# Expert products as plain fp32 matmuls on unsplit rows, with weights loaded straight to their place

**Profiler page.** The page is one execution under the profiler, slowest core; times in us unless marked ns, Lnnn a source line. Parts: engine busy times, 40 slices in busy tenths (PEclk is TensorE's granted clock), DMA queues, the critical chain, the costliest instruction groups (busy, mean ns, idle before and its releaser), DMA issues.

```text
span 568.4 us, 9681 instructions
## 1 busy us (share of the span) xinstructions
PE 454.2 (80%) x3080; PEld 372.0 (65%) x3080; DVE 403.1 (71%) x1061; ACT 201.7 (35%) x469; POOL 182.8 (32%) x171
## 2 busy tenths in 40 slices
PE   5599999999999996188883699998995646888910
PEld 5467766766676996177773588886895546777800
DVE  6979888988997764856636657768855686666642
ACT  3233132213223641044431245563834413444400
POOL 4905101110110162175027112121168527441063
PEclk9799999999999997579987699999899557999965
DMA  8201220222122051045254033400056304443243
GB/s 284 90 11 65 74 75 0 74 74 77 52 72 100 10 169 37 11 120 153 81 156 135 28 100 116 143 23 30 1 167 196 101 15 115 137 130 97 82 114 111
DMA packets 27428, 51.53 MB, mean 91 GB/s; under 512 B 5184, under 2 KB 16832, under 8 KB 27392
## 3 DMA queue, kind: packets, MB, share of 16 engines
q1 hardware_dynamic: 23264, 39.79, 21.1%
q0 software_dynamic: 4128, 11.28, 7.4%
HBM read 40.83 MB, written 10.22 MB: 90 GB/s over the span
## 4 chain that ended last, share of the span: by engine, by line
PE 52%; DVE 18%; issue 15%; POOL 7%; DMA 4%; ACT 3%; SPq 0%; POOLq 0%; ACTq 0%; DVEq 0%
PE ps L527 12%; PE ps L528 10%; PE ps L529 10%; PE ps L679 8%; POOL qc L507 4%; POOL probs L470 2%; PE ps L575 2%; PE ps L627 2%; DVE hid L1473 2%; DVE silu L1468 2%; DMA qc<-expert_rows,slot_i 2%; ACT silu L1087 2%; PE ps L548 1%; PE ps L585 1%; PE ps L797 1%
## 5 line engine op out<-in xcount | busy, mean ns | idle before, releaser
L470 POOL TENSOR_TENSOR probs<-probs,rowrec 128x512 f32<-128x512 f32 x28 | 28.6, 1042 | 160.7 <-DVE rowrec L1257 160.7
L491 POOL DMA_INDIRECT qb<-stream_rows,gather_rows x54 | 51.2, 948 | 67.5 <-DVE gather_rows L1426 35.9
L527 PE MATMUL ps<-big,ring_hi 128*128 x162 | 53.3, 329 | 19.0 <-DVE hid L1473 11.5
L929 ACT ACTIVATE big<-ps 128x512 fp32r<-128x512 f32 (+3 forms) x80 | 41.4, 560 | 60.7 <-PE ps L585 53.9
L1219 DVE TENSOR_TENSOR big<-ps,big 128x512 fp32r<-128x512 f32 (+3 forms) x80 | 47.3, 632 | 21.1 <-ACT big L929 20.9
L527 PE MATMUL ps<-xs_hi,A_hi 128*128 128x512 f32 x128 | 53.2, 416 | 5.1 <-DVE xs_lo L1210 5.1
L527 PE MATMUL ps<-big 128*128 128x256 f32 (+3 forms) x172 | 52.9, 308 | 0.0
L528 PE MATMUL ps<-big 128*128 128x256 f32 (+3 forms) x172 | 52.4, 305 | 0.0
L529 PE MATMUL ps<-big 128*128 128x256 f32 (+3 forms) x172 | 52.3, 304 | 0.0
L527 PEld LDWEIGHTS ps<-big,ring_hi 128*128 128x128 f32 x162 | 31.9, 197 | 31.0 <-issue 30.9
L528 PE MATMUL ps<-xs_lo,A_hi 128*128 128x512 f32 x128 | 51.2, 400 | 0.0
(11 more groups left out here) (156 smaller groups left out, 1112.9 us busy)
## 6 DMA issues: line engine op xcount, KB each, us to landing
WF<-ffn SPq DMA_DIRECT2D x18, 384.0 KB, 3.3
expert_rows<-qs SPq DMA_DIRECT2D x54, 128.0 KB, 1.8
W<-attn SPq DMA_DIRECT2D x8, 704.0 KB, 4.1
W<-attn SPq DMA_DIRECT2D x8, 672.0 KB, 4.1
W<-attn SPq DMA_DIRECT2D x16, 320.0 KB, 4.4
G<-ffn SPq DMA_DIRECT2D x7, 384.0 KB, 3.7
stream_rows<-qb SPq DMA_DIRECT2D x16, 128.0 KB, 2.3
X<-x SPq DMA_DIRECT2D x4, 256.0 KB, 4.6
```

What stands on the lines that cost most here:

```text
L470: nc.gpsimd.tensor_tensor(part, part, rowrec[:, 4 * h:4 * h + 4, :].unsqueeze(3).to_broadcast([P, 4, 2, L]), ALU.mult).then_inc(s.p, 1)
L491: nc.gpsimd.indirect_dma_start(XG[:, u, :], None, rows_d[n], bass.IndirectOffsetOnAxis(gather_rows[:, b:b + 1], 0)).then_inc(xg_landed[u], 16)
L527: nc.tensor.matmul(dst, lhs[0], rhs[0], start=start, stop=False)
L929: return nc.scalar.activation(dst, src, ACT.Copy)
```

**Starting point.**

| what | value |
|---|---|
| time, median of 3 (lowest, highest) | 568.59 us (566.81, 569.2) |
| the profiled execution: time, span | 570.22 us, 568.4 us |
| TensorE matmul / weight load busy | 454.2 us (80%) / 372.0 us (65%) |
| VectorE, ScalarE, GpSimd busy | 403.1 us (71%), 201.7 us (35%), 182.8 us (32%) |
| mean granted TensorE clock | 0.891 |
| DMA moved | 51.53 MB, mean 91 GB/s |

**Computes.**

```python
x = x + tanh(g_xattn[0]) * L0_xattn(layernorm(x), ctx, ...)
x = x + tanh(g_ffn[0])   * L0_ffn(layernorm(x), router, gate_up, down)
x = x + tanh(g_xattn[1]) * L1_xattn(layernorm(x), ctx, ...)
x = x + tanh(g_ffn[1])   * L1_ffn(layernorm(x), Wr, bias, Wg, Wu, Wd, sWg, sWu, sWd)

# L1_ffn (L0_ffn is the same without bias and shared expert, 8 experts)
probs = softmax(xt @ Wr.T + bias)
topk_val, topk_idx = top_k(probs, 2)
w = topk_val / (sum(topk_val) + 1e-9)
g = einsum('th,ehi->tei', xt, Wg)
u = einsum('th,ehi->tei', xt, Wu)
y = einsum('tei,eih->teh', silu(g) * u, Wd)          # h = 256, i = 128
routed = einsum('tke,tk,teh->th', one_hot(topk_idx), w, y)
shared = silu(xt @ sWg) * (xt @ sWu) @ sWd
return routed + shared
```

**Patch.** Rows and hidden values stay fp32 in one ring instead of two, and every expert product is one fp32 matmul in place of three fp32r matmuls. With that go the upper and lower parts of rows, hidden values, weights and, ahead of the second expert stage, of the layer norm's output. Each expert's weights are loaded by one DMA straight to their place in the memory that `big` covers (a second tile name, `experts_s`, for the same memory, of fp32 type); a load waits for the attention to be through with that place, and TensorE waits for groups of loads. The read of the next block's expert place into a register moves from ahead of a block's gate and up products to behind those of the block before it. All block outputs are copied by VectorE (before: odd ones; ScalarE the even ones), into G instead of half of qs.

```diff
+GROUPS = ((0, 3, 6, 8), (0, 1, 6, 11, 17))
...
+        with nc.sbuf_tensor("experts_s", [P, N0 + 2 * HP * DM], F32) as experts_s:
+            pass
         big = sb("big", [P, N0 + 2 * HP * DM], F32R)
...
-        raw = [WF[0][:], WF[1][:], G[:, 0:PACKF]]
...
+        YS = G[:].rearrange("p (t d) -> p t d", d=DM)
+        row_hot = sb("row_hot", [P, NT, 2, P], F16)
+        token_hot = WF[0][:, 0:HALF // 2].bitcast(F16).rearrange("p (t k b) -> p t k b", t=NT, k=2)
+        weights_s = experts_s
+        shared_s = WF[1]
...
-        ring = [[sb(f"ring{u}_{part}", [P, DM + INTER], F32R) for part in ("hi", "lo")] for u in range(2)]
+        ring = [sb(f"ring{u}", [P, DM + INTER]) for u in range(2)]
...
         def room_for(engine, n, e):
 
-            end = EXPERT0[n] + (e + 1) * EXPERT
-            if e == E1:
-                engine.wait_ge(at[n].g, 2 * HP)
-            elif end <= PT0:
+            end = EXPERT0[n] + (e + 1) * PACKF
+            if e < E1:
                 engine.wait_ge(at[n].c, NB)
-            else:
-                engine.wait_ge(at[n].o, NT if end > N0 else (end - PT0 - 1) // (2 * TOK) + 1)
+                if end > PT0:
+                    engine.wait_ge(at[n].o, (end - PT0 - 1) // (2 * TOK) + 1)
...
             def load_expert(n, k, src):
 
-                u = k % RAW
-                if k >= RAW:
-                    sp.wait_ge(*ff[n].elo(k - RAW + 1))
-                elif k == 2:
-                    sp.wait_ge(at[n].s, 2 * HP)
-                sp.dma_start(raw[u], src[LOADS[n][k]]).then_inc(ff[n].w[u].sem, 16)
+                e = LOADS[n][k]
+                room_for(sp, n, e)
+                sp.dma_start(weights_of(n, e), src[e]).then_inc(ff[n].w[group_of(n, k)].sem, 16)
...
-            def lower_weights(n):
-
-                s = ff[n]
-                for k, e in enumerate(LOADS[n]):
-                    pool.wait_ge(*s.ehi(k + 1))
-                    hi, lo = upper_lower(n, e)
-                    nc.gpsimd.tensor_tensor(lo, raw[k % RAW], hi.bitcast(F32), ALU.subtract).then_inc(s.elo.sem, 1)
-
...
+                def load_place(b):
+
+                    if b == 0:
+                        pe.wait_ge(*s.at(1))
+                    table[b] = pe.value_load(expert_at[0:1, b:b + 1], min_val=EXPERT0[n],
+                                             max_val=EXPERT0[n] + (ne - 1) * PACKF)
+
+                def expert_part(b, offset):
+
+                    return weights_s[:, offset:][:, bass.ds(table[b], GU)]
+
                 def gate_up(i):
...
                         if b == 0:
-                            pe.wait_ge(*s.at(1))
-                        pe.wait_ge(*s.elo(min(b, ne - 1) + 1 + n))
-                        at_b = pe.value_load(expert_at[0:1, b:b + 1], min_val=EXPERT0[n],
-                                             max_val=EXPERT0[n] + (ne - 1) * EXPERT)
-                        table[b] = at_b
-                        pe.wait_ge(*s.t_lo(b + 1))
-                        rows = [[part[:, c * P:(c + 1) * P] for part in ring[b % 2]] for c in range(NCH)]
-                        cols = [[big[:, bass.ds(at_b + (a * PACKF + c * GU), GU)] for a in range(2)]
-                                for c in range(NCH)]
+                            load_place(0)
+                        expert_loaded(pe, n, min(b, ne - 1) + n)
+                        pe.wait_ge(*s.t_ev(b + 1))
+                        rows = [ring[b % 2][:, c * P:(c + 1) * P] for c in range(NCH)]
+                        cols = [expert_part(b, c * GU) for c in range(NCH)]
                     if i >= 2:
                         pe.wait_ge(*s.hid(i - 1))
                     for c in range(NCH):
-                        last = product(psum[GU_BANK + u][:, 0:GU], rows[c], cols[c], start=(c == 0), stop=(c == NCH - 1))
+                        last = nc.tensor.matmul(psum[GU_BANK + u][:, 0:GU], rows[c], cols[c], start=(c == 0), stop=(c == NCH - 1))
                     last.then_inc(s.gu.sem, 1)
+                    if b is not None and b + 1 < j.blocks:
+                        load_place(b + 1)
...
-                    product(psum[OUT_BANK + i % 2][:, 0:DM], [part[:, DM:] for part in ring[i % 2]],
-                            cols).then_inc(s.d.sem, 1)
+                    pe.wait_ge(*s.ht_ev(i + 1))
+                    nc.tensor.matmul(psum[OUT_BANK + i % 2][:, 0:DM], ring[i % 2][:, DM:], cols,
+                                     start=True, stop=True).then_inc(s.d.sem, 1)
...
-                if n == 0:
-                    upper_weights(0, 0, 1, 2, 3, 4)
-                    normalise(1, 0)
-                    upper_weights(0, 5, 6, 7)
-                    whole_tiles(1, 0, (0, 1))
-                    normalise(1, 1)
-                    whole_tiles(1, 1, (0, 1))
-                else:
-                    upper_weights(1, *range(6))
-                    normalise(3, 0)
-                    upper_weights(1, 6, 7, 8, 9)
-                    whole_tiles(3, 0, (0, 1))
-                    transposed_tiles(3, 0, (0, 1))
-                    upper_weights(1, 10, 11, 12)
-                    normalise(3, 1)
-                    upper_weights(1, 13)
-                    whole_tiles(3, 1, (0, 1))
-                    transposed_tiles(3, 1, (0, 1))
-                    upper_weights(1, 14, 15, 16)
+                for g in range(2):
+                    normalise(l, g)
+                    whole_tiles(l, g, (0, 1))
...
-                            elif out % 2:
+                            else:
                                 block_output(out)
-                        if block is not None:
-                            block_lower(j.block(block))
-                        if mid is not None:
-                            hidden_lower(mid)
...
-            layer_norm(3, lambda t: add_output(at[1], 1, t), (0, 1), lower_at=NT - 1)
+            normalise(3, 0, lambda t: add_output(at[1], 1, t))
+            normalise(3, 1, lambda t: add_output(at[1], 1, t))
```

More of the change, by code:

```diff
@@ L46 @@
 EXPERT0 = (PT0, 0)
-XG_RING, YS_RING, CG_RING, RAW = 8, 4, 8, 3
+GROUPS = ((0, 3, 6, 8), (0, 1, 6, 11, 17))
+XG_RING, YS_RING, CG_RING = 8, 4, 8
 def columns(*widths):
@@ L238, in adds_before, with evictions @@
                 return sum(1 for k in range(i) if j.block(k) is None)
-            def evictions(j, i, parity):
-                return sum(1 for k in range(i) if k % 2 == parity and j.block(k) is not None)
+            def evictions(j, i):
+                return i - j.adds_before(i)
             def order(j, lo, hi):
@@ L249, in order, with loaded_group @@
                            i if lo <= i < hi else None)
+        def loaded_group(n, g):
+            return GROUPS[n][g + 1] - GROUPS[n][g] if g + 1 < len(GROUPS[n]) else 0
         jobs = [Jobs(n) for n in range(2)]
[L252 to L256, removed]
+        FF_COUNTS = dict(rows=16 * NT, logits=2, mask=1, rank=1, hot=NT, table=1, ids=1, at=1,
+                         slots=1, shift=1, rexp=1, t=NBLK[0], t_ev=NBLK[0],
+                         **{k: jobs[0].all for k in ("gu", "tanh", "silu", "hid", "ht", "ht_ev", "d")},
+                         x=2 * NT, y=jobs[0].evictions(jobs[0].all),
+                         **{f"w{g}": 16 * loaded_group(0, g) for g in range(4)})
         FF_SEMS = {k: sem(f"ff_{k}") for k in FF_COUNTS}
@@ L261, in __init__ @@
                 m = {k: Mark(FF_SEMS[k], n * count) for k, count in FF_COUNTS.items()}
-                s.w, s.y = [m[f"w{u}"] for u in range(RAW)], [m["y0"], m["y1"]]
-                s.ehi, s.elo, s.rows, s.logits = m["ehi"], m["elo"], m["rows"], m["logits"]
+                s.w, s.y = [m[f"w{g}"] for g in range(4)], m["y"]
+                s.rows, s.logits = m["rows"], m["logits"]
                 s.mask, s.rank, s.hot, s.table = m["mask"], m["rank"], m["hot"], m["table"]
                 s.ids, s.at, s.slots, s.shift, s.rexp = m["ids"], m["at"], m["slots"], m["shift"], m["rexp"]
-                s.t, s.t_hi, s.t_lo = m["t"], m["t_hi"], m["t_lo"]
+                s.t, s.t_ev = m["t"], m["t_ev"]
                 s.gu, s.tanh, s.silu, s.hid = m["gu"], m["tanh"], m["silu"], m["hid"]
-                s.ht, s.ht_hi, s.ht_lo, s.d, s.x = m["ht"], m["ht_hi"], m["ht_lo"], m["d"], m["x"]
+                s.ht, s.ht_ev, s.d, s.x = m["ht"], m["ht_ev"], m["d"], m["x"]
         ln = [LnSems(n) for n in range(4)]
@@ L287, in build, with weights_of, group_of, expert_loaded @@
         LOADS = (tuple(range(E0)), (E1, *range(E1)))
-        def upper_lower(n, e):
+        def weights_of(n, e):
             if e == E1:
-                return [part[:].rearrange("p c d -> p (c d)") for part in SHARED]
-            start = EXPERT0[n] + e * EXPERT
-            return [big[:, start:start + PACKF], big[:, start + PACKF:start + EXPERT]]
+                return shared_s[:]
+            return weights_s[:, EXPERT0[n] + e * PACKF:EXPERT0[n] + (e + 1) * PACKF]
+        def group_of(n, k):
+            return sum(1 for g in GROUPS[n][1:] if k >= g)
```

(110 more changed lines are left out.)

15 lines of the change are left out of this document (3 added, 12 removed).

**Outcome.** Change in run time: -4.0%.

The changed kernel takes 546.08 us (median of 10 runs, 542.47 to 548.69) against 569.41 us (10 runs, 566.46 to 570.68) before: ratio 0.9598, 95% interval 0.9569 to 0.9626.

The account below looks back on a forecast made before the run. TensorE was to bound the expert blocks at 1.7 us each, with VectorE and the GpSimd gathers staying under that. From 568.6 us, minus 16 (blocks), 7 (weight splitting) and 1 (routing), came about 545 us, range 534 to 557.

Parts of the forecast that it names:

- The blocks: Both expert stages: a block falls from 2.0 to 1.7 us, so 54 blocks give back about 16 us.
- The price of fp32: Expert products on TensorE: three fp32 products take 1.30 us against 1.08 for nine, costing 0.22 us a block.
- the step that failed: Expert blocks: the register load, moved behind the gate and up products, is covered by their 0.87 us; most of the gap goes.
- The rival: Expert blocks, from the follow-up runs: the lower parts and their waits set the pace, not the read; no chance given.
- The stretch ahead of layer 1's blocks: Ahead of the second expert stage: splitting 17 experts holds up the last layer norm, 7 us; missing lower parts in routing, 1 us.
- The strongest way to slower: Register load still stalls TensorE 0.6 us a block (2.25 us), later weight loads eat the 7 us: about 580; slower 0.05.
- the second gain: Ahead of the second expert stage: 7 us from no longer splitting 17 experts on ScalarE and GpSimd.

**Why the prediction was right in its sum and wrong in one reason.**

**The main cause.** The change took 23 us off 569 us (546.08, ratio 0.9598). In the profiled executions 14.1 us of it came from the blocks of the two expert stages (7.5 and 6.6 us): a gap of about 0.57 us a block ahead of TensorE's products closed, while the products themselves grew by about 0.2 us. Another 9.4 us came from the stretch ahead of layer 1's blocks (5.8 up to its second router product, 3.7 from there), where the splitting of layer 1's weights into an upper and a lower part no longer disturbs ScalarE and VectorE.

**The blocks: size right.** A block was forecast to fall from 2.0 to 1.7 us, 16 us over 54 blocks. It fell to 1.63 us (in layer 1 from 2.01 to 1.67 on average) and gave 14.1 us. Layer 1 gave less than its share, 6.6 us. About 2.2 us of that stand behind its blocks: the last store of block outputs took 3.2 us where it took 2.0 before, and the four jobs of the shared expert that run there take 1.41 us each where they took 1.18, for their own weights stood at fixed addresses already and had no gap to close. Part of the miss is this execution's: with the read put back to its old place the last store took 1.75 us, and the time from the router to the first gather of outputs was 83.9 us against 86.1 us here.

**The price of fp32: right.** It was read from other fp32 products of the kernel, 1.69 ns a column, that three fp32 products cost TensorE 1.30 us where nine fp32r products cost 1.08. With the nine fp32r products at fixed weight addresses a block took 1.40 us, with three fp32 ones 1.63: 0.23 us more for the arithmetic, against the forecast 0.22. The Trainium skill, "FP8 and Floating Point Precision", section "TensorE Precision Notes", says that a true fp32 product makes four passes through the array. The trace agrees roughly: 0.43 us for an fp32 product of 256 columns against 0.12 us for an fp32r one, a ratio of 3.6.

**Why the gap closed: the step that failed.** Before, TensorE's weight loads stood idle about 0.57 us a block ahead of the products, with nothing that the profile shows to wait for. The prediction saw that the program reads the expert's place into a register there and works out addresses, put the gap down to the read, and reckoned that it closes because the change moves the read behind other work. That step failed: moving the read is not what closed the gap. With the read put back to its old place in the changed kernel, the time stayed at 544.2 us and the block at 1.63 us. With only the read moved in the kernel before, the gap moved along with it (0.47 us, now ahead of the down product), the time fell by 0.8% (0.9918) and the block to 1.91 us, where the prediction's reasoning gives about 1.5. That the block's size came out right is luck in this respect.

The rival, that the round trip of lower parts through ScalarE and VectorE set the pace, is wrong as well: with the weights at fixed addresses and every lower part still made and waited for, the block fell to 1.40 us and the time to 546.6 us. The wait for VectorE's hidden rows, which the profile before names for 11.5 of the 19.0 us that the same products' matmul records stood idle, was kept there too. With the read and the check of its value kept beside fixed addresses it stayed at 1.40 us (548.8 us), so the read alone does not stop TensorE. What the gap needs is the operands addressed through the register: the nine products of a block took their weights at six such addresses, each set up by an instruction of its own. In TensorE's program a block reads (ISA is a register instruction; the two behind a read check its bounds; waits are left out):

```
before                                      after
TENSOR_LOAD expert_at, ISA x2               ISA, MATMUL 128x256 (fp32)
ISA, MATMUL 128x256   three times:          ISA, MATMUL 128x256
ISA, MATMUL 128x256   gate and up (2),      TENSOR_LOAD expert_at, ISA x2
     MATMUL 128x256   down (1)              ISA, MATMUL 128x256
MATMUL 128x128 x3 (transposes)              MATMUL 128x128 x3
```

The change cuts six set-ups to three, and each stands beside a product that keeps the array busy for 0.43 us instead of 0.12; the array is full (30.00 of 30 us busy, 25.30 before). Which of the two fills it is not shown: with one short product for three, and three set-ups, the weight loads still stood idle 0.7 us a block, but there VectorE, 8.8 of 10 us busy, may have set the pace. How the lost 0.5 to 0.6 us divides between the set-ups and the read is open too: moving the read early returned about 0.1 us, fixed addresses all, and no run kept all six set-ups without a read. In the steps behind the last block, two set-ups without a read left no gap (1.18 us a step).

**The stretch ahead of layer 1's blocks: sizes 5.8 and 3.7 us for 7 and 1.** That weight splitting held up the last layer norm was right, but the way was seen only in part, and the two sizes miss in opposite directions. The prediction thought of ScalarE's queue and got 7 us from the difference of the two layers. 2.0 of the 5.8 us are that queue, as the trace shows it: the transposed rows stood behind a weight copy that waited 3.6 us for its load. 3.5 us are GpSimd's subtractions, which held VectorE's short layer-norm steps up until they ended (1.65 and 1.69 us for operations that take 0.16). Of the 3.7 us in the routing, forecast at 1, 1.6 are the same kind of hold on one step (1.98 us against 0.42), and about 2 came because the first blocks' lower parts waited behind the routing weights on VectorE; these last two are read from the traces and tested by no run. With sixteen such subtractions put back on GpSimd alone, into a tile that nobody reads, the changed kernel took 553.9 us instead of 546.1, and in the first half's layer norm every second step took 1.32 us. The Trainium skill, "SBUF — State Buffer", section "SBUF: two separate sides", says that VectorE and GpSimd share a pair of SBUF ports under an exclusive lock, held for a whole instruction by whichever starts first, where VectorE's operation runs in a two-port mode, or has two SBUF inputs while GpSimd's reads SBUF. The trace agrees for the two-input steps (1.69 us, ending 0.02 us after GpSimd's); an int32 step with one input was held for 1.65 us too, and no run here shows in which mode it ran.

**The strongest way to slower did not come.** It was that the read still stalls TensorE by 0.6 us a block ahead of the down product, and that later weight loads eat the second gain. With fp32 products there is no such stall (1.63 us a block), and no cost of the later loads is seen: from the router to the first block the time fell by 3.7 us.

**What to carry to other kernels.**

Before a matmul is made cheaper or dearer, look whether the array or its instruction stream sets the pace: idle time of the weight-load side with no releaser, ahead of products with register-addressed operands, was 0.6 us of a 2.0 us block here, and fewer, longer products filled it although each took 0.43 us instead of 0.12. A gap that stands next to an instruction need not be that instruction's alone, and moving the instruction may only move the gap; fix the operands and keep the instruction, or the reverse, one at a time, before it gets the credit. And when work leaves GpSimd, look for VectorE steps on the path that end with GpSimd's operations: their time comes back as well.

**What the runs showed of the hardware.**

Short VectorE operations on 128x4 values, 0.16 us by themselves, took up to 1.69 us beside GpSimd operations on 128x768, and with GpSimd subtracting without pause every second one of a run of eleven was held for 1.32 us, at GpSimd's period of 1.55 us a pair. A register read on TensorE whose value is only checked cost no time that can be seen (1.40 us a block with and without), while nine products of 0.12 us each that took their weights at six register addresses, the read included, lost 0.5 to 0.6 us a block against the same products at fixed addresses. With three fp32 products of 0.43 us each, three register addresses and a read cost nothing that shows, wherever the read stood (1.63 us a block).
